# Self-attention in a fused tower: upper score blocks with mirrored rows, exponentials taken straight into the turned layout, the context divided at the end

## What was changed

The scores of row block i are multiplied only for columns from i * 128 on. VectorE copies each block to SBUF (`score`) and takes its row maxima in the same instruction. The blocks left of the diagonal are made by transposing the kept blocks of earlier rows (`mirror`). ScalarE takes the exponential of every row once for the row sums (`sum_row`). The maxima are spread over all partitions as a row (`spread_maxes`); VectorE subtracts them from the scores (`shift`), and the exponential of the result is, by symmetry, the turned probability without its division. It is taken twice, as float16 (`probs_hi`) and as float32 (`probs`), and GpSimd makes the lo part. The inverses of the sums are spread likewise (`spread_inverses`, `keep_spread`), VectorE multiplies the context by them, and GpSimd adds it to `h`. VectorE instead of ScalarE makes the float32 copy of the normalised y. The lists of all engines are reordered.

```diff
                                     ALU.mult, ALU.mult).then_inc(norm_ready[n], 1)
 
+                def probs_lo(j):
+                    pool.wait_ge(probs_ready, LC * t + j + 1)
...
+                        .then_inc(x_lo_ready, 1)
+
+                def add_context(c):
+                    pool.wait_ge(context_scaled, HC * t + c + 1)
+                    pool.sem_inc(pool_held, 1)
+                    G.tensor_tensor(row(t, c), W["score"][:, c, :], row(t, c), ALU.add).then_inc(h2_ready, 1)
...
+                if t is not None:
+                    probs_lo(0)
+                    probs_lo(1)
                 if a is not None:
-                    for c in range(HC):
-                        norm(a, 0, c)
-                    for c in range(HC):
-                        pool.wait_ge(x_hi_ready, HC * a + c + 1)
-                        G.tensor_tensor(W["x_lo"][:, c, :], W["whole"][:, c, :], W["x_hi"][:, c, :], ALU.subtract)\
-                            .then_inc(x_lo_ready, 1)
+                    norm(a, 0, 0)
+                if t is not None:
+                    probs_lo(2)
+                    probs_lo(3)
+                if a is not None:
+                    norm(a, 0, 1)
...
+                    add_context(0)
+                    norm(t, 1, 0)
+                    add_context(1)
+                    y_low(0)
+                    norm(t, 1, 1)
+                    y_low(1)
...
             def step(t, u, v, a):
...
+                    rows, cols = slice(i * P, (i + 1) * P), slice(i * P, L)
+                    bank = A[i % 2][:, cols]
                     for c in range(HC):
                         hi, lo = W["x_hi"][:, c, :], W["x_lo"][:, c, :]
-                        mm(bank, hi[:, rows], hi, start=(c == 0), stop=False)
-                        mm(bank, hi[:, rows], lo, start=False, stop=False)
-                        last = mm(bank, lo[:, rows], hi, start=False, stop=(c == HC - 1))
+                        mm(bank, hi[:, rows], hi[:, cols], start=(c == 0), stop=False)
+                        mm(bank, hi[:, rows], lo[:, cols], start=False, stop=False)
+                        last = mm(bank, lo[:, rows], hi[:, cols], start=False, stop=(c == HC - 1))
+                    if i == 0:
+                        last.then_inc(scores_ready, 1)
+
+                def mirror(i):
+
+                    pe.wait_ge(score_kept, LC * t + i)
+                    for r in range(i):
+                        last = transpose(nc, A[i % 2][:, r * P:(r + 1) * P], W["score"][:, r, i * P:(i + 1) * P], ident)
                     last.then_inc(scores_ready, 1)
...
-                        last = transpose(nc, A[i // 3][:, j * P:(j + 1) * P], W["probs"][:, i, j * P:(j + 1) * P],
-                                         ident, start=(j == 0), stop=(j == LC - 1))
-                    last.then_inc(probs_turned, 1)
+                def spread(column, done):
+
+                    for i in range(LC):
+                        last = transpose(nc, A[1][:, i * P:(i + 1) * P],
+                                         W[column][:, i:i + 1].to_broadcast([P, P]), ident)
+                    last.then_inc(done, 1)
+
+                def spread_maxes():
+                    pe.wait_ge(score_kept, LC * t + LC)
+                    spread("row_max", maxes_spread)
+
+                def spread_inverses():
+                    pe.wait_ge(sums_inverse, t + 1)
+                    pe.wait_ge(shifted, LC * t + LC)
...
+                    if t is not None and c == 0:
+                        pe.wait_ge(score_kept, LC * t + 3)
+                    elif t is not None:
+                        pe.wait_ge(spread_ready, t + 1)
                     for m in range(M):
                         last = transpose(nc, A[c][:, m * P:(m + 1) * P], h[:, m, c * P:(c + 1) * P], ident,
...
                     last.then_inc(x_turned, 1)
 
                 def context(c):
-                    if c == 0:
-                        pe.wait_ge(p_lo_ready, LC * t + LC)
                     if a is not None:
                         pe.wait_ge(x_hi_ready, HC * a + c + 1)
+                    elif c == 0:
+                        pe.wait_ge(score_kept, LC * t + 3)
+                    else:
+                        pe.wait_ge(spread_ready, t + 1)
                     for j in range(LC):
+                        if c == 0:
+                            pe.wait_ge(p_lo_ready, LC * t + j + 1)
                         hi, lo = W["xt_hi"][:, c, j, :], W["xt_lo"][:, c, j, :]
...
-                        pe.wait_ge(h2_ready, HC * t + n + 1)
+                        pe.wait_ge(context_scaled, HC * t + n + 1)
                     bank = A[n][:].bitcast(F16)
...
                     for e in range(E):
                         last = mm(O_BANK[:], W["hidden_t"][:, c, e, :], W["down"][:, e, :], start=(e == 0), stop=(e == E - 1))
@@ -784,33 +838,32 @@
                     scores(1)
                 if u is not None:
                     turn_y(0)
-                if v is not None:
-                    down(v, 0)
+                if t is not None:
+                    mirror(1)
+                    scores(2)
                 if u is not None:
                     turn_y(1)
                 if t is not None:
-                    turn_probs(0)
-                    scores(2)
+                    mirror(2)
+                    scores(3)
+                    mirror(3)
                 if u is not None:
                     router(0)
                     router(1)
                 if t is not None:
-                    turn_probs(1)
+                    spread_maxes()
                 if v is not None:
                     turn_hidden(v, 1)
-                if t is not None:
-                    scores(3)
-                    turn_probs(2)
-                if u is not None:
-                    up(0, 0)
+                    down(v, 0)
                 if a is not None:
                     turn_h(0)
+                if u is not None:
+                    up(0, 0)
+                    up(0, 1)
+                if t is not None:
+                    spread_inverses()
                 if v is not None:
                     down(v, 1)
-                if t is not None:
-                    turn_probs(3)
-                if u is not None:
-                    up(0, 1)
                 if a is not None:
                     turn_h(1)
                 if t is not None:
@@ -835,21 +888,29 @@
             S = nc.scalar
 
             def step(t, u, v, a):
-                def exp(i):
-                    act.wait_ge(max_ready, LC * t + i + 1)
-                    S.activation(W["probs"][:, i, :], A[min(i, 1)][:], ACT.Exp, bias=W["neg_max"][:, i:i + 1],
-                                 accum_out=W["row_sum"][:, i:i + 1]).then_inc(exp_ready, 1)
+                def sum_row(i):
+                    act.wait_ge(max_ready, 2 * t + i // 2 + 1)
+                    S.activation(W["p_hi"][:, i, :], W["score"][:, i, :], ACT.Exp, bias=W["neg_max"][:, i:i + 1],
+                                 accum_out=W["row_sum"][:, i:i + 1]).then_inc(sums_ready, 1)
+
+                def probs_hi(j):
+                    act.wait_ge(shifted, LC * t + j + 1)
+                    S.activation(W["p_hi"][:, j, :], W["score"][:, j, :], ACT.Exp).then_inc(p_hi_ready, 1)
+
+                def probs(j):
+                    act.wait_ge(p_hi_ready, LC * t + j + 1)
+                    S.activation(W["score"][:, j, :], W["score"][:, j, :], ACT.Exp).then_inc(probs_ready, 1)
+
+                def keep_spread():
+                    act.wait_ge(inverses_spread, t + 1)
+                    act.wait_ge(p_lo_ready, LC * t + 3)
+                    S.activation(W["score"][:, 2, :], A[1][:], ACT.Copy).then_inc(spread_ready, 1)
...
-                    for to in ("whole", hi):
+                    for to in ("whole", hi)[n:]:
...
                 if t is not None:
-                    exp(0)
-                    exp(1)
+                    sum_row(0)
+                    sum_row(1)
+                if u is not None:
+                    copy_yt()
+                if t is not None:
+                    sum_row(2)
+                    sum_row(3)
                     probs_hi(0)
-                if u is not None:
-                    copy_yt()
-                if t is not None:
-                    exp(2)
                     probs_hi(1)
+                    probs(0)
                     probs_hi(2)
-                    exp(3)
+                    probs(1)
+                    probs_hi(3)
+                    probs(2)
+                    probs(3)
                 if u is not None:
                     gap_exp()
                     silu(0, 0)
+                if t is not None:
+                    keep_spread()
                 if a is not None:
                     keep_h(0)
-                if t is not None:
-                    probs_hi(3)
-                if a is not None:
                     normalise(0, a, 0, A[0][:], "x_hi", x_hi_ready)
```

(189 more changed lines are left out.)

19 lines of the change are left out of this document (1 added, 18 removed).

## The program it belongs to

```python
h = tok(x, ...)                                   # (32, 256, 512)
xn = layernorm(h)                                 # over the last axis
scores = einsum('bci,bcj->bij', xn, xn)           # 512 x 512 for each of 32 items, symmetric in i, j
weights = softmax(scores, axis=-1)
h = h + einsum('bij,bcj->bci', weights, xn)
h = h + ffn(layernorm(h))                         # 8 experts of 128, the best 2 weighted by a softmax
```

## The kernel as it stood

| | before |
|---|---|
| median of 3 runs | 1143.88 us (1143.82 to 1143.9) |
| the profiled execution: its own time, its span | 1145.49 us, 1143.7 us |
| busy, TensorE matmuls (PE) | 1000.6 us (87%) |
| busy, VectorE (DVE) | 933.1 us (82%) |
| busy, ScalarE (ACT) | 730.1 us (64%) |
| busy, GpSimd (POOL) | 422.5 us (37%) |
| granted TensorE clock, mean | 0.992 |
| the chain that ended last, by engine | PE 54%, ACT 8%, issue 8%, DVE 6%, POOL 4% |

### Profiler output for the unedited kernel

How to read it: one execution, slowest core, us unless ns; L and a number is a source line. 1 busy time by engine, 2 the same in 40 slices (tenths; PEclk the granted TensorE clock), 3 DMA queues, 4 the chain that set the end, 5 groups by cost and what they waited for, 6 DMA issues and landing times.

```text
span 1143.7 us, 22893 instructions
## 1 busy us (share of the span) xinstructions
PE 1000.6 (87%) x6818; PEld 603.9 (53%) x6912; DVE 933.1 (82%) x2359; ACT 730.1 (64%) x1191; POOL 422.5 (37%) x618
## 2 busy tenths in 40 slices
PE   0006999948999999999999999999999999999997
PEld 0005899824555555555555555555555555555553
DVE  8998999845888887888888888888888888888875
ACT  5403666645666666767777767676677667666753
POOL 1675666563333333333333333333333333333321
PEclk9999999979999999999999999999999999999999
DMA  1001222191010001110000001100000000000001
GB/s 33 0 0 38 64 65 66 43 119 28 29 38 37 37 37 46 48 44 37 37 37 37 37 37 42 41 37 37 37 37 37 37 37 37 37 37 37 37 22 44
DMA packets 34417, 45.19 MB, mean 40 GB/s; under 512 B 12640, under 2 KB 22240, under 8 KB 34400
## 3 DMA queue, kind: packets, MB, share of 16 engines
q1 hardware_dynamic: 24912, 41.84, 10.1%
q0 software_dynamic: 9488, 3.15, 2.5%
HBM read 15.09 MB, written 16.78 MB: 28 GB/s over the span
## 4 chain that ended last, share of the span: by engine, by line
PE 54%; ACT 8%; issue 8%; DVE 6%; POOL 4%; POOLq 0%; ACTq 0%; DVEq 0%
PE bank L64 12%; PE bank L758 10%; PE bank L704 5%; PE bank L779 5%; PE bank L705 5%; PE bank L706 5%; PE bank L670 4%; PE bank L671 4%; PE bank L672 4%; ACT yt L845 3%; ACT x_hi L868 2%; DVE stats L939 2%; ACT p_hi L850 2%; POOL scale L627 2%; PE bank L742 1%
## 5 line engine op out<-in xcount | busy, mean ns | idle before, releaser
L758 PE MATMUL bank<-up,yt 128*128 128x512 bf16 x961 | 232.9, 379 | 3.4
L625 POOL TENSOR_SCALAR scale<-moments 128x1 f32<-128x1 f32 x128 | 28.5, 223 | 524.9 <-DVE moments L942 522.0
L492 PE MATMUL mix<-p,q 128*128 128x128 f32 x512 | 103.8, 285 | 102.6 <-DVE q L449 102.6
L758 PEld LDWEIGHTS bank<-up,yt 128*128 128x128 f16 x1024 | 98.8, 98 | 100.0 <-DVE hidden L999 0.6
L999 DVE SCALAR_TENSOR_TENSOR hidden<-bank,gates,silu 128x128 bf16<-128x128 f32 x512 | 140.7, 343 | 1.6 <-ACT silu L855 1.5
L492 PEld LDWEIGHTS mix<-p,q 128*128 128x128 f32 x512 | 79.2, 195 | 108.0 <-issue 107.9
L850 ACT ACTIVATE p_hi<-bank 128x512 f16<-128x512 f32 x128 | 76.1, 595 | 83.3 <-PE bank L64 79.3
L779 PE MATMUL bank<-down,hidden_t 128*128 128x512 bf16 x481 | 114.6, 379 | 3.4 <-DVE hidden_t L1007 1.7
L855 ACT ACTIVATE silu<-bank 128x512 f32<-128x512 f32 x128 | 76.4, 597 | 55.8 <-PE bank L758 55.5
L959 DVE TENSOR_TENSOR p_lo<-bank,p_hi 128x512 f16<-128x512 f32 x128 | 88.2, 689 | 18.2 <-ACT p_hi L850 17.1
L704 PE MATMUL bank<-p_hi,xt_hi 128*128 128x512 f16 x256 | 98.3, 384 | 2.8 <-ACT x_hi L868 0.5
(11 more groups left out here) (152 smaller groups left out, 2213.2 us busy)
## 6 DMA issues: line engine op xcount, KB each, us to landing
out<-h_t SPq DMA_DIRECT2D x64, 256.0 KB, 2.0
h<-h_t SPq DMA_DIRECT2D x31, 512.0 KB, 2.9
c<-in_c SPq DMA_DIRECT2D x128, 64.0 KB, 2.2
up<-in_w POOLq DMA_DIRECT2D x16, 128.0 KB, 4.4
down<-in_w POOLq DMA_DIRECT2D x1, 1024.0 KB, 10.3
h_t<-in_log_dt SPq DMA_DIRECT2D x1, 128.0 KB, 3.2
h_t<-in_w_imag SPq DMA_DIRECT2D x2, 64.0 KB, 2.7
h_t<-in_log_w_real SPq DMA_DIRECT2D x2, 64.0 KB, 2.5
```

Of the source, the lines that this page charges most:

```text
L492: last = nc.tensor.matmul(PS[2 * p + s][:, h * P:(h + 1) * P], W[term][s][:, h, :, :].rearrange("p a1 a0 -> p (a1 a0)"), W["p"][p][:, :, s ...
L758: last = mm(F[2 * half + w][:], W["yt"][:, c, 0, k, :], W["up"][:, k, half, w, :], start=(k == 0), stop=(k == LC - 1))
```

## Expected

TensorE was taken to bound the old kernel, a serial path the new: `context(0)` moves from 17.5 to 18.9 us, the 9.99 us behind stays, step about 28.9 us; over 30 or so steps 40 us more, 1184 us, range 1140 to 1220.

## On the chip

Change in run time: +14.2%.

The changed kernel takes 1306.84 us (median of 4 runs, 1306.48 to 1307.07) against 1143.89 us: 1.1423 times the time of before, interval 1.1403 to 1.1443. It is 163 us slower, where 1184 us was predicted and 1220 us was the end of the range.

A forecast was written before the change was run, and what follows sets the result against it.

The forecast's parts named there:

- the head: Start of a step: VectorE keeps a block before the next is mirrored; first `sum_row` 5 us after the first score matmul.
- TensorE's saving: TensorE's work in a loop step: from 27.14 us busy to about 25.3 us needed.
- The terms that were listed: TensorE, per step: score columns 1.9 us less, four groups of transposes at 0.44 us each gone, 14 single ones 1.5 us more.
- The serial path: Step from first score matmul through VectorE, ScalarE and GpSimd to `context(0)`, near 18.9 us instead of 17.5; step about 28.9 us.
- The sum: The step's laid-out times: head, exponentials, lo parts, `context(0)` near 18.9 us, unchanged last stretch of 9.99 us; about 28.9 us.
- The doubled exponentials: ScalarE, after the row sums: eight exponentials on the path from about 9.4 to 13.9 us, pitch about 0.55 us.
- The third lo part on GpSimd: Needed by `keep_spread`; at 1.16 us each, held behind a norm that waits for VectorE, ending at 16.4 us.
- The clock: TensorE in the loop: the forecast has no term for a lower clock.

## Review

### Why the prediction was wrong

The prediction was that the kernel becomes slower by 40 us, by a step of 28.9 us where it had been 27.49. It became slower by 163 us, by steps of 31.20 us at full clock and 32.4 us on average.

**The main cause.** The step is set by a ring of waits and not by TensorE's work. The ring runs from the context through VectorE, GpSimd and ScalarE to the normalised y, from there through the head of the next step and the softmax to the next context. The change lengthened it: the front of a step, up to the first context matmul, grew from 17.50 to 21.22 us at full clock, the stretch behind it stayed at 10 us. That is 115 of the 163 us. Another 37 us came nearly all with a clock that fell to half for a part of three steps in four, and about 9 us at the end of the loop. That TensorE's work does not set the step is shown directly. With the scores multiplied in full again TensorE was busy 0.93 us more in a full-clock step of the changed kernel, and the step was 31.22 us against 31.20. In a kernel with GpSimd's list reordered and the addition on VectorE it was busy 0.86 us more, and the kernel took 1220.62 us against 1220.02. The ring itself is read from the waits in the trace; one run shows that it passes through the addition on GpSimd (below).

**TensorE's saving: near its size, worth nothing.** It was put at 27.14 to about 25.3 us a step and was 25.71. The terms that were listed, 1.9 and 1.8 us less and 1.5 us more, give 25.0 from 27.14; 25.3 is what they leave of the whole step of 27.49. It was also said that TensorE bounded the old kernel. It was idle there for only 0.35 us a step, and no run tests how long the old ring was by itself. With the mirroring put alone into the old kernel TensorE was busy 26.05 us a step, and the kernel took 1181.13 us instead of 1145.26: it did not pay there either. Some of that loss may belong to two waits that this kernel alone needed.

**The serial path: right in kind, short by 2.3 us.** The first context matmul was laid at 18.9 us after the start of the step and came at 21.22. The first step that failed is the head. The first `sum_row`, the exponential that makes a row sum, was put at 5 us and came at 6.45 (634.92 less 628.47), and the eight exponentials behind the sums were put at 9.4 us and began at 11.12 (639.59 less 628.47). The sum took y as ready in time. ScalarE stood idle for 3.40 us until GpSimd had normalised the second half of y, and then made `y_hi` and loaded a table before it came to the first row sum. VectorE waited for the same normalisation before it kept the second score block, and TensorE waited 1.74 us for `y_lo` before it mirrored the third. The sum missed that the change had moved the context's addition to GpSimd and had put `y_low(0)`, which waits for VectorE, ahead of that normalisation. With all four lo parts put first in GpSimd's list and `y_low(0)` behind the normalisation, a full-clock step fell only from 31.20 to 30.68 us. Moving the addition back to VectorE as well took it to 29.67 us and the kernel from 1253.93 to 1220.02 us.

**The doubled exponentials: at their size, not on the path here.** Eight exponentials were put at 4.5 us behind each other and took 4.3 us (639.59 to 643.93). They were laid on the path. With four of them left out the kernel took 1301.6 us instead of 1306.84, and ScalarE waited 3.2 us for the lo part where it had waited 1.27. That holds for this order of GpSimd's list. With the lo parts put first, leaving the four out gave 1251.38 us instead of 1253.93, at a lower clock; in the third step, which both kernels ran at full clock, it gave 28.39 us instead of 29.47.

**The third lo part on GpSimd: a true wait with another behind it.** It was predicted to end at 16.4 us; `keep_spread`, the copy on ScalarE that waits for it and frees a bank, started at 18.74. With the four lo parts put first in GpSimd's list, and nothing else changed, the wait was gone, and the kernel still took 1295.55 us: the normalisation of x had moved behind them.

**The clock: missed.** The sum held TensorE at full clock, as it was in the old loop. The Trainium skill, "TensorE: Matmul & The Clock Gate", section "The HAM clock gate (the "warmup" mystery)", says that the clock is set by how busy the engine has been of late. The trace agrees as far as it goes: in the 6 us before one such fall TensorE was busy 4.03 us, the clock fell during a wait of 1.73 us for `y_lo`, and then it was about half (1.2 GHz) for some 7 us. Two windows, and the matmul behind the wait:

```profile
691.93:697.93 6.00, 4.03 (x30) 2.13 (x27) 4.43 (x12) 2.10 (x4) 2.70 (x5) 1.00 0.00 0
697.93:704.93 7.00, 5.19 (x47) 4.67 (x49) 3.73 (x14) 5.21 (x11) 1.15 (x1) 0.55 0.00 0
...
699.21 0.58 PE L65 MATMUL bank<-ident,y_hi 128*128 128x128 f16 x4 [1.73 <-POOL y_lo L658]
```

With the score matmuls back in this stretch, and the mirror's transposes and waits gone, the changed kernel took 1277.52 us instead of 1306.84, nearly all of it clock.

**What stays open.** With order and addition repaired 76 us remain over the kernel before, 2.2 us a step. The mirroring is not their cause, since the step is the same with it and without it. Keeping a score block by a copy, the maxima and inverses spread through TensorE, the bank held until `keep_spread`, the second exponentials and the lo parts on GpSimd are what is left of the change there; but for the indication on the exponentials above, no run separates them. The order of the y instructions was never run without the order of the lo parts. Nor is it shown why the clock fell in some kernels and not in others with as much idle time: a kernel that was idle 5.4 us of 30.68 kept it in all but one step of the settled loop.

### What to carry to other kernels

Matmul work taken from an engine that is busy 99% of a step pays only as far as the waits through the other engines let it. Follow what each engine's list must wait for around the whole step, across its end, before paying for less matmul work with work and hops elsewhere; a cheap test is to add matmul work and see whether the time moves. Here that was done only after the change. When an instruction moves to another engine, look at what stands ahead of it in that engine's list and at who waits for it in the next step. Matmuls taken from a stretch that is already short of work can cost clock too.

### What the runs showed of the hardware

In the changed kernel the granted clock of TensorE was 0.89 to 0.95 in three steps of four, and they took 32.26 to 33.29 us where the fourth took 31.20 at full clock. Less work does not bring that by itself: with the mirroring alone in the kernel before, TensorE was busy 1.1 us less a step and the clock stayed at 1.00.

GpSimd held VectorE up. While GpSimd made lo parts, a 128x2 multiplication on VectorE took 0.87 us, and 0.16 us in the kernel before; a 128x512 addition of two SBUF tiles took 1.29 us beside GpSimd's `x_lo`, and 0.69 us without. Timelines of GpSimd and VectorE in the kernel with the addition on VectorE:

```profile
639.54 4.50 POOL L642 TENSOR_TENSOR p_lo<-score,p_hi 128x512 f16<-128x512 f32 x4 [7.30 <-ACT score L898]
...
643.19 0.87 DVE L1059 TENSOR_TENSOR weight<-weight,gap_exp 128x2 f32<-128x2 f32 x1
...
650.48 1.16 POOL L647 TENSOR_TENSOR x_lo<-whole,x_hi 128x512 f16<-128x512 f32 x1 [0.45 <-ACT x_hi L925]
650.90 1.29 DVE L1088 TENSOR_TENSOR h_t<-score,h_t 128x512 f32 x1 [0.24 <-DVE score L1085]
...
655.24 0.69 DVE L1088 TENSOR_TENSOR h_t<-score,h_t 128x512 f32 x1 [0.24 <-DVE score L1085]
```

The Trainium skill, "SBUF — State Buffer", section "Who interferes with whom", states that a VectorE instruction with two SBUF inputs contends with a GpSimd instruction that reads SBUF. These rows agree.
